# Gate's products, exponential and choice of groups moved ahead of the shared network's second half

## What was changed

Three orders change, one on each engine; the work is the same. On TensorE `gate_logits` is issued ahead of `hidden(1)`, and so waits itself for the second half's rows. On ScalarE the gate's exponential is issued ahead of the second half's `silu`. On VectorE `centre_logits` and `choose_groups` go ahead of the second half's `gated`.

```diff
@@ ScalarE, body of a pass
                 take_rows(1)
+                await_taken(act, g, ("gate",))
+                gate_exp.by(nc.scalar.activation(gate[0:N, 1, :, :], gate[0:N, 0, :, :], ACT.Exp, scale=1.0 / F_SCALE))
                 for q in range(SHC):
                     silu(1, q)
                 if not prepare:
                     ...
-                await_taken(act, g, ("gate",))
-                gate_exp.by(nc.scalar.activation(gate[0:N, 1, :, :], gate[0:N, 0, :, :], ACT.Exp, scale=1.0 / F_SCALE))
@@ VectorE, body of a pass
                 turn_next(3)
+                centre_logits()
+                choose_groups()
                 gated(1, 0)
                 gated(1, 1)
-                centre_logits()
-                choose_groups()
                 turn_next(4)
@@ TensorE
                 def gate_logits():
 
+                    await_taken(pe, g, ("fT", 1))
                     bank = claim(g, ("gate",))
@@ TensorE, body of a pass
                 project_next(3)
+                gate_logits()
                 hidden(1)
-                gate_logits()
                 project_next(4)
```

## What the kernel has to compute

```python
h = h + attention(layernorm(h))          # 16 heads of 64, rotary positions
h = h + ffn(layernorm(h))

def ffn(x):                              # 16 experts in 4 groups of 4, inner width 128
    orig = softmax(x @ gate_w.T)
    scores = orig + gate_b
    group_scores = top_k(scores.reshape(T, 4, 4), 2)[0].sum(-1)
    keep = two best groups
    idx = top_k(where(keep, scores, -inf), 2)[1]
    y = sum over the two chosen experts e of orig[e] * expert_e(x)
    z = (silu(x @ ws1 + bs1) * (x @ ws3 + bs3)) @ ws2 + bs2     # shared network, inner width 256
    return y + z
```

## Where the time went without the edit

| what | value |
|---|---|
| median of 3 runs | 999.9 us (998.11 to 1003.41) |
| the profiled execution | 999.89 us, span 998.1 us |
| TensorE matmul busy (PE) | 826.4 us, 83% |
| VectorE busy (DVE) | 709.9 us, 71% |
| ScalarE busy (ACT) | 419.3 us, 42% |
| GpSimd busy (POOL) | 454.1 us, 45% |
| chain that ended last | PE 65%, DVE 15%, ACT 6%, issue 5% |
| mean granted TensorE clock | 0.92 of full speed |

### Its profile

The page is one execution under the profiler, slowest core; times in us unless marked ns, Lnnn a source line. Parts: engine busy times, 40 slices in busy tenths (PEclk is TensorE's granted clock), DMA queues, the critical chain, the costliest instruction groups (busy, mean ns, idle before and its releaser), DMA issues.

```text
span 998.1 us, 22065 instructions
## 1 busy us (share of the span) xinstructions
PE 826.4 (83%) x7394; PEld 614.7 (62%) x7394; DVE 709.9 (71%) x2068; ACT 419.3 (42%) x1568; POOL 454.1 (45%) x451
## 2 busy tenths in 40 slices
PE   5679789889988988998898899889888339999940
PEld 3445776667577667766765776677577226666620
DVE  4767778687777867787787778677653627777746
ACT  4442842662374256327525631752553014334310
POOL 0327434752573365347436543743552124444430
PEclk9979999999989989998998999899989659999975
DMA  9423000100010010001001100100110454444489
GB/s 370 175 77 138 2 17 4 42 22 20 21 44 8 13 41 23 20 20 44 1 20 34 30 20 20 40 6 1 33 32 7 131 147 147 137 146 141 144 302 358
DMA packets 40125, 74.84 MB, mean 75 GB/s; under 512 B 8528, under 2 KB 28368, under 8 KB 39504
## 3 DMA queue, kind: packets, MB, share of 16 engines
q1 hardware_dynamic: 23384, 42.85, 12.9%
q0 software_dynamic: 9600, 17.93, 5.7%
q10 hardware_dynamic: 7032, 12.65, 3.9%
HBM read 44.48 MB, written 28.89 MB: 74 GB/s over the span
## 4 chain that ended last, share of the span: by engine, by line
PE 65%; DVE 15%; ACT 6%; issue 5%; DMA 4%; POOL 3%; SPq 2%; ACTq 0%; DVEq 0%; POOLq 0%
PE ps L1513 13%; PE ps L1586 9%; PE ps L1731 6%; PE ps L1551 5%; PE ps L1575 5%; PE ps L1524 5%; PE ps L1637 4%; ACT vp_space L824 4%; PE ps L1744 4%; PE ps L1609 4%; PE ps L1561 3%; DVE probT_space L1090 3%; POOL vp_space L687 2%; DVE smax L1077 2%; DMA rope_space<-expert_results 2%
## 5 line engine op out<-in xcount | busy, mean ns | idle before, releaser
L824 ACT ACTIVATE vp_space<-ps,smax 114x114 f32<-114x114 f32 x512 | 173.0, 391 | 74.8 <-DVE smax L1077 74.8
L687 POOL TENSOR_TENSOR vp_space<-vp_space,srec 114x456 f32<-114x456 f32 x128 | 123.7, 995 | 128.3 <-DVE srec L1084 128.1
L1513 PE MATMUL ps<-xT,w_parts 128*128 128x456 f16 x768 | 158.7, 360 | 5.7 <-DVE xT L1053 4.6
L677 POOL TENSOR_TENSOR qk_space<-qk_space,rope_space 128x456 f32<-128x456 f32 x64 | 73.6, 1150 | 168.3 <-DVE rope_space L1065 168.2
L824 ACT ACTIVATION_READ_ACCUMULATOR vp_space<-ps,smax 114x1 f32 x512 | 124.3, 243 | 0.0
L1513 PEld LDWEIGHTS ps<-xT,w_parts 128*128 128x128 f16 x768 | 74.1, 99 | 76.2 <-issue 10.0
L748 POOL DMA_INDIRECT expert_results<-qk_space,e_id x72 | 69.0, 959 | 91.3 <-DVE qk_space L1439 79.8
L1586 PE MATMUL ps<-w_parts,oT 128*114 128x256 f16 x768 | 91.5, 276 | 6.6 <-ACT probT_space L836 5.8
L695 POOL DMA_INDIRECT expert_lists<-rows,row_of x64 | 73.1, 1142 | 47.9 <-DVE tables L1245 26.3
L1077 DVE TENSOR_REDUCE smax<-ps 114x4 f32<-114x456 f32 x128 | 72.0, 624 | 31.9 <-PE ps L1551 31.9
L1561 PE MATMUL ps<-first,vp_space 114*114 114x114 f32 x512 | 71.3, 271 | 27.5 <-DVE probT_space L1090 20.1
(11 more groups left out here) (196 smaller groups left out, 1459.8 us busy)
## 6 DMA issues: line engine op xcount, KB each, us to landing
vp_space<-expert_lists SPq DMA_DIRECT2D x72, 144.5 KB, 2.3
w_space<-in_w_all SPq DMA_DIRECT2D x8, 512.0 KB, 13.2
w_space<-in_w SPq DMA_DIRECT2D x1, 4096.0 KB, 12.4
qk_space<-expert_results SPq DMA_DIRECT2D x8, 456.0 KB, 7.1
rope_space<-expert_results SPq DMA_DIRECT2D x8, 456.0 KB, 9.9
qk_space<-in_patches SPq DMA_DIRECT2D x9, 384.0 KB, 13.1
h<-in_txt SPq DMA_DIRECT2D x8, 308.0 KB
sums_without_experts<-h ACTq DMA_DIRECT2D x8, 308.0 KB
```

Source lines behind the costliest of these rows:

```text
L677: rope_sum.by(nc.gpsimd.tensor_tensor(t[:, 0, :], t[:, 0, :], other[:, 0, :], ALU.subtract))
L687: s_norm.by(nc.gpsimd.tensor_tensor(p, p, srec[0:N, b % 2, r, :].unsqueeze(2).to_broadcast([N, 4, N]), ALU.mult))
L824: last = nc.scalar.activation(prob[0:N, b % 2, r, j, :], ps[0:N, bank, j * N:(j + 1) * N], ACT.Exp, bias=smax[0:N, b % 2, r, j:j + 1], acc ...
L1513: last = nc.tensor.matmul(ps[:, bank, 0:GT], wqk[:, wp, kc, which, half, j * 128:(j + 1) * 128], xT[:, xp, kc, :], start=(kc == 0 and (wp, ...
```

## On the chip

Change in run time: +2.4%.

The changed kernel takes 1023.47 us (median of four runs, 1022.4 to 1026.74), against 999.9 us before: a ratio of 1.0237, 95% interval 1.0199 to 1.0274. The prediction was 1013 us, range 1005 to 1019: it had the direction and 13.1 of the 23.6 us, and the measured time lies outside its range. On a second chip the same pair gave 1.0183 (1.011 to 1.0256).

What follows compares the result with a forecast made beforehand. TensorE was taken to set the time in passes with preparation. 999.9 us + 16.8 for seven waits - 2 for the last pass gave about 1014, put at 1013 us for possible absorption, range 1005 to 1019.

Steps and rivals of the forecast that it cites:

- The wait: TensorE ahead of the shared output, in seven passes with preparation: idle 2.2 us, priced +2.4 x 7 = +16.8 us.
- 0.3 us for a signal: Between the gate's products on TensorE and centring on VectorE: some 0.3 us, so centring begins near 330.27.
- 5.57 us from centring to the end of the groups: VectorE's steps ahead of the gatings: taken at their old length of 5.57 us, ending at 335.84.
- something for GpSimd: GpSimd running beside VectorE's short steps may add 0.2 us in a pass.
- Absorption: A wait later in a pass may absorb some loss: 1013 instead of about 1014 us; if all seven waits, 996.5 us.
- The last pass: Nothing to fill with: choosing ends about 780.3 instead of 783.84, 3.5 us earlier; counted as -2 us.
- a slow output behind idle time: Last pass's shared output, late and after an idle stretch, may eat part of the 3.5 us; -2 counted.
- The clock in the seven other passes: TensorE's work behind the wait, to the next scores: its own chain, with no term for the clock.
- ScalarE's table loads: Additional loads on ScalarE in the seven passes: no term in the sum.

## Review

### Why the prediction was half right

**Main cause.** VectorE was given centring and the 20 small steps of choosing the groups, 5.85 us in all, ahead of the two gatings that TensorE's shared output needs. TensorE, which had no gap there before, waits 2.3 us (2.14 us of it between matmuls by the profile) in each of seven passes: 2.3 x 7 = 16.1 us. Behind four of these seven waits the shared output also ran in part at half clock and took 1.69 us longer. With the gatings alone put back ahead of the groups, the wait and the slow outputs were gone and passes were 88.7 us again, as against 88.4 us before and 92.2 us with the change.

**The wait: right in size, partly by luck.** It was forecast by starting the gate's products where the hidden products had started, then adding 0.3 us for a signal, 5.57 us from centring to the end of the groups, and two gatings; that gave 2.2 us, and 2.4 with something for GpSimd. Measured are 2.29 us: the tile ahead ended near 345.65 and the output began at 347.94. Two errors cancelled. The 0.3 us were misread: in the kernel before, VectorE stood idle for 0.28 us, but centring began only 0.03 us behind the end of the products (332.36 against 332.33), and now it is 0.02 us (341.16 against 341.14). The steps took 5.85 instead of 5.57 us. That is one step (L1187) of 0.55 instead of 0.23 us, which ran beside a GpSimd product (341.77 to 342.91); that GpSimd lengthened it was not tested.

**Absorption: none, as the sum had it.** The terms add up to 1014.7 us; the forecast was put at 1013 in case a later wait took up some of the loss. None did. All from the shared output to the next scores is TensorE's own chain, and it came later by the whole wait: from the fourth projected tile to the scores it was 353.54 - 326.45 = 27.1 us and is 367.05 - 337.60 = 29.5 us.

**The last pass: right sign, near in size.** The forecast was 3.5 us from the steps, reduced to 2 for a slow output behind idle time; measured are 1.6 us. The experts were chosen 3.75 us earlier, but TensorE was still at the shared output, which took 5.37 us at partly half clock. With the gatings moved ahead of the last five steps of the choice, that output took 3.68 us and the last pass gained 3.75 us.

**The clock in the seven other passes: the step that failed.** The prediction's sum took TensorE's work behind the wait at its old speed and held no term for the clock. It had noted that an output behind an idle stretch may be slow, but only for the last pass. Six passes grew by 22.7 us, of which the waits are 6 x 2.3 = 13.8 us; 8.9 us are left. In four of these six passes (the seventh pass had a fast one) the shared output right behind the wait took 5.37 instead of 3.68 us, at a mean granted clock of 0.68: 4 x 1.69 = 6.8 us. Of the other 2.1 us, 1.5 us are half clock on 32 products in the attention that follows the wait at 347.94. TensorE's timeline, the kernel before and then the changed kernel:

```profile
382.14 1.78 PE L1575 MATMUL ps<-probT_space,vp_space 114*64 114x114 f32 x32 [0.92 <-DVE probT_space L1090]
```

```profile
395.53 3.31 PE L1575 MATMUL ps<-probT_space,vp_space 114*64 114x114 f32 x32 [0.93 <-DVE probT_space L1090]
```

That these belong to the wait is not shown; the kernel before also has such a 3.31 us, at 736.64. That the slow outputs belong to it is shown: when the wait was filled with 2.3 us of useless matmuls, all seven outputs took 3.68 us. That kernel took 1014.3 us, near the sum without a term for the clock, 999.9 + 16.1 - 1.6 = 1014.4 us, though on another chip (the kernel before took 1002.3 us there). The Trainium skill, "TensorE: Matmul & The Clock Gate", section "A second HAM failure mode: psum-queue depth-cycling", tells of a kernel that cycled through PSUM banks and in which frequent short idle times of TensorE between groups of matmuls made its clock swing between half and full rate. By that the seven waits should cost more than their length, and this trace agrees, with 3.8 us more a pass for a wait of 2.3 us; a wait of 1.1 us brought no slow output. Why four of the seven outputs were slow and three were not stays open.

**ScalarE's table loads: rightly left out.** The change makes exponential and silu alternate, which adds 14 loads of 1.28 us. ScalarE's timeline of the changed kernel, in one pass and at the start of the next:

```profile
341.68 0.26 ACT L868 ACTIVATE gate<-gate 114x64 f32<-114x64 f32 x1 [2.21 <-DVE gate L1180]
341.96 1.28 ACT L844 ACT_TABLE_LOAD   x1
343.25 0.79 ACT L844 ACTIVATE vp_space<-ps,tables 128x228 f32<-128x228 f32 x2
...
369.09 1.28 ACT L824 ACT_TABLE_LOAD   x1 [4.41 <-issue]
370.39 0.36 ACT L824 ACTIVATE vp_space<-ps,smax 114x114 f32<-114x114 f32 x1
```

The first load is over, and silu behind it ends at 344.04, 3 us before VectorE reaches the gatings. The second stands ahead of the next pass's first exponential, which came 3.34 us behind the start of the scores (367.05), where it came 3.58 us behind it before (353.54 to 357.12). The profile's chain of waits names this load, but by this comparison its removal would bring at most some tenths, and with the gatings put back and all 14 loads kept, passes took 88.7 us. The Trainium skill, "ScalarE: Activation LUTs", section "What ACT_TABLE_LOAD costs", gives 1283 ns for the load and about 1380 ns more of draining for every switch to a different set. The loads here took 1283 ns each, as it says, but the timeline shows no such draining: silu began at 343.25, 0.01 us behind its load, and the load 0.02 us behind the exponential.

### What to carry to other kernels

Before a long row of small steps is put ahead of a short step, look who waits for the short one: here 0.9 us of gatings fed the engine that sets the time, while the choice that the 5.6 us serve had been ready 5.4 us before TensorE asked for it in the kernel before (344.65 against 350.05). Price a new idle time on TensorE at its length and add a term for the clock, by what a slow and a fast instance of the next matmuls differ in the profile (here 1.7 us on an output of 3.7 us, in four of seven passes). Where the same pass can take 85.5 or 88.9 us by the clock alone, compare single passes and their waits, not only medians.

### What the runs showed that was not expected

- Identical passes of one execution differed by 3.4 us by the granted clock alone (85.49 us at 1.00, 88.92 us at 0.94, with the gate's products moved alone). The kernel before ranged from 983.4 to 1005.97 us on one chip, one longer run aside, but from 998.11 to 1003.41 us on another.
- A wait of 2.3 us on TensorE brought half clock right behind it in four of seven passes, in each of two profiles of the changed kernel; a wait of 1.1 us in none of seven.
- Moving the gate's products alone, a reordering that takes away no wait, gave 0.9872 (0.9803 to 0.9941), with mean granted clocks of 0.935 to 0.940 in its shorter runs against 0.916 to 0.926 before; the kernel before reached 0.943, at 983.4 us, on another chip.
- With the two gatings ahead of the last five steps of the choice, the passes waited 1.1 us each and the last pass gained 3.75 us, where the change as made gained 1.6 us.
